# FFN behind a Mamba layer: where sums and rests are computed, in what order products run, where the last down weights lie

**Profiler page.** How to read it: one execution, slowest core, us unless ns; L and a number is a source line. 1 busy time by engine, 2 the same in 40 slices (tenths; PEclk the granted TensorE clock), 3 DMA queues, 4 the chain that set the end, 5 groups by cost and what they waited for, 6 DMA issues and landing times.

```text
span 1636.3 us, 36031 instructions
## 1 busy us (share of the span) xinstructions
PE 1613.7 (99%) x10794; PEld 1286.1 (79%) x10794; DVE 1316.8 (80%) x2033; ACT 1002.2 (61%) x2020; POOL 548.0 (33%) x483
## 2 busy tenths in 40 slices
PE   8999999999999999999999999999999999899998
PEld 6777878787888787878787878787878877687876
DVE  5878887788778877887788778877887789786754
ACT  6557775577557755775577557755775577445421
POOL 2364342234224422442244224422442243235400
PEclk9999999999999999999999999999999999999999
DMA  4247552245225532452255225522552255012101
GB/s 171 88 142 203 141 139 78 75 134 139 79 72 134 140 81 71 135 139 82 69 136 138 83 67 138 139 83 65 139 140 83 60 144 135 14 33 72 64 26 38
DMA packets 75699, 168.13 MB, mean 103 GB/s; under 512 B 15376, under 2 KB 18064, under 8 KB 75536
## 3 DMA queue, kind: packets, MB, share of 16 engines
q1 hardware_dynamic: 75520, 167.05, 36.6%
q10 hardware_dynamic: 144, 0.66, 0.1%
HBM read 157.70 MB, written 9.96 MB: 102 GB/s over the span
## 4 chain that ended last, share of the span: by engine, by line
PE 90%; DVE 3%; POOL 2%; SPq 1%; DMA 1%; issue 1%; ACT 1%; POOLq 0%; ACTq 0%; DVEq 0%
PE ip L1350 46%; PE ip L1526 21%; PE yp L1463 9%; PE tr L1443 3%; PE ip L1629 3%; PE yp L1350 2%; PE df L1568 1%; PE tr L1568 1%; PE yp L1568 1%; PE ip L1568 1%; PE yp L1498 1%; DVE red L1088 0%; POOL x_sums_lo L535 0%; DVE xc L922 0%; DMA w_raw<-bc_pack 0%
## 5 line engine op out<-in xcount | busy, mean ns | idle before, releaser
L1350 PE MATMUL ip<-x_hi,w_hi 128*128 128x512 f32 x1120 | 455.4, 407 | 1.0 <-issue 0.8
L1350 PE MATMUL ip<-x_lo,w_hi 128*128 128x512 f32 x1120 | 444.0, 396 | 0.0
L1350 PE MATMUL ip<-x_hi,w_lo 128*128 128x512 f32 x1120 | 443.4, 396 | 0.0
L660 ACT ACTIVATE df<-cum_i,neg_cum_j 128x256 f32<-128x256 f32 (+3 forms) x1024 | 354.1, 385 | 81.4 <-DVE m_sb L1019 75.6
L922 DVE SCALAR_TENSOR_TENSOR xc<-ip,prm,xc 128x510 f32<-128x510 f32 (+2 forms) x432 | 321.8, 746 | 66.6 <-ACT xc L592 56.1
L418 POOL TENSOR_TENSOR w_lo<-w_raw,w_hi 128x1024 fp32r<-128x1024 f32 x71 | 156.2, 2200 | 364.8 <-ACT w_hi L571 364.8
L1019 DVE SCALAR_TENSOR_TENSOR m_sb<-df,g_sb 128x320 f32<-128x320 f32 x512 | 242.6, 486 | 42.6 <-ACT df L660 32.2
L1350 PEld LDWEIGHTS ip<-x_hi,w_hi 128*128 128x128 f32 x1120 | 210.9, 188 | 58.3 <-issue 12.0
L1350 PEld LDWEIGHTS ip<-x_hi,w_lo 128*128 128x128 f32 x1120 | 210.9, 188 | 51.1
L1350 PEld LDWEIGHTS ip<-x_lo,w_hi 128*128 128x128 f32 x1120 | 211.2, 189 | 45.7
L494 POOL TENSOR_TENSOR work<-work 128x512 f32 (+1 forms) x128 | 163.0, 1294 | 175.9 <-DVE work L1026 175.8
(11 more groups left out here) (216 smaller groups left out, 2245.9 us busy)
## 6 DMA issues: line engine op xcount, KB each, us to landing
cum_i<-cum_scratch SPq DMA_DIRECT2D x512, 160.0 KB, 3.0
w_raw<-in_pack SPq DMA_DIRECT2D x64, 514.5 KB, 4.2
wo_raw<-out_pack SPq DMA_DIRECT2D x64, 257.0 KB, 2.6
w_raw<-gu_pack SPq DMA_DIRECT2D x11, 512.0 KB, 3.6
g_sb<-g_scratch SPq DMA_DIRECT2D x8, 640.0 KB, 5.4
g_scratch<-work SPq DMA_DIRECT2D x7, 640.0 KB, 3.2
w_raw<-bc_pack SPq DMA_DIRECT2D x8, 517.0 KB, 4.2
wo_raw<-down_pack SPq DMA_DIRECT2D x11, 256.0 KB, 2.6
```

Source lines behind the costliest of these rows:

```text
L660: last = act.activation(df[:, u % 2, cols], cum_i[:, q, h, half, cols], ACT.Exp, bias=neg_cum_j[:, 4 * q + c, head])
L1350: last = pe.matmul(bank, r(w[:, par, at:at + P]), r(x), start=(n == 0), stop=(n == 3 * KC - 1))
```

**Starting point.**

| what | before |
|---|---|
| time, median of 3 | 1636.29 us (1636.03 to 1636.9) |
| profiled execution: its time, its span | 1638.11 us, 1636.3 us |
| PE (TensorE matmul) busy | 1613.7 us, 99% of the span |
| DVE (VectorE) busy | 1316.8 us, 80% |
| ACT (ScalarE) busy | 1002.2 us, 61% |
| POOL (GpSimd) busy | 548.0 us, 33% |
| granted TensorE clock, whole span | 0.998 of full speed |
| the FFN's folds, then down | about 1475 to 1566 us, then 1567 to 1630 us of the span |

**Task.**

```python
x = layernorm(x + mamba2(x))          # 4 x 256 tokens, 512 wide; unchanged here
# the FFN, 1376 wide, weights int32 with a scale for each output row
g = einsum('bsh,ih->bsi', x, gate_wq * gate_scale)
u = einsum('bsh,ih->bsi', x, up_wq * up_scale)
x = layernorm(x + einsum('bsi,hi->bsh', g * u, down_wq * down_scale))
```

**Modification.**

- `x_sum_rest` of sum 2 goes from GpSimd to VectorE, behind the weight rest of block 2; GpSimd computes the weight sums of block 3 before the rest of sum 3.
- In each fold the product with x sum 3 is put ahead of the second half of product 0; VectorE waits for five products of the fold where it waited for six.
- The down weights of blocks 8 and 9 go to the odd buffer of `w_hi`/`w_lo`, those of block 10 to the first chunk of `x_hi`/`x_lo`, where all three went to chunks 0 to 2 of `x_hi`/`x_lo`.
- The last fold is taken out of the loops: the scaling and splitting of down weight 8, and the first h split and rest, stand ahead of its products.

```diff
--- before.py
+++ after.py
@@ -191,12 +191,16 @@
         fg_done, fu_done, fg_evac, fh_done = sem("fg_done"), sem("fu_done"), sem("fg_evac"), sem("fh_done")
         f_float, s_sum, s_hi, s_lo = sem("f_float"), sem("s_sum"), sem("s_hi"), sem("s_lo")
         xf_done, t_sum, t_hi, t_lo = sem("xf_done"), sem("t_sum"), sem("t_hi"), sem("t_lo")
+        t_lo_third = sem("t_lo_third")
         prod_done, p1_done, comb_done, h_second = sem("prod_done"), sem("p1_done"), sem("comb_done"), sem("h_second")
         h_hi, h_lo, h_used, fo_done, fo_free = (sem(n) for n in ("h_hi", "h_lo", "h_used", "fo_done", "fo_free"))
 
         def late_down(n):
 
-            return x_hi[:, n - LATE, 0:HID], x_lo[:, n - LATE, 0:HID]
+            if n == FB - 1:
+                return x_hi[:, 0, 0:HID], x_lo[:, 0, 0:HID]
+            o = (n - LATE) * HID
+            return w_hi[:, 1, o:o + HID], w_lo[:, 1, o:o + HID]
 
         def group_loop(engine):
 
@@ -540,10 +544,12 @@
                 pool.tensor_tensor(h_sb[:, n, HALF:TOK], gate_second, up_second, ALU.mult).then_inc(h_second, 1)
 
             weight_sums(N0)
-            for i in range(4):
-                x_sum_rest(i)
+            x_sum_rest(0)
+            x_sum_rest(1)
+            weight_sums(N0 + 1)
+            x_sum_rest(3)
             for n in range(N0, FB):
-                if n + 1 < FB:
+                if N0 + 1 < n + 1 < FB:
                     weight_sums(n + 1)
                 if n > N0:
                     times_second(n - 1)
@@ -847,15 +853,14 @@
             gu_float(N0 + 1)
             act.wait_ge(fsc_done, 1)
             x_sum_round(3)
-            for n in range(N0, FB):
+            for n in range(N0, FB - 1):
                 first_out(n)
                 if n + 1 < FB:
                     gu_round(n + 1)
                     w_sum_round(n + 1)
                 if n + 2 < FB:
                     gu_float(n + 2)
-                if n - N0 < LATE:
-                    down_hi(n - N0, n % 2, wo_hi[:, n - N0, :])
+                down_hi(n - N0, n % 2, wo_hi[:, n - N0, :])
 
             def h_split(t, c, par):
                 nb = min(4, FB - 4 * c)
@@ -866,18 +871,17 @@
                     act.wait_ge(h_used, t * 2 + c // 2)
                 act.copy(r(yt_hi[:, par, 0:nb, :]), h_sb[:, 4 * c:4 * c + nb, bass.ts(t, P)]).then_inc(h_hi, 1)
 
+            first_out(FB - 1)
             act.wait_ge(prod_done, prods(FB - 1, 2))
             act.wait_ge(comb_done, combs(LATE, 0))
-            act.wait_ge(h_second, LATE - N0)
             h_split(0, 0, 0)
+            down_hi(LATE, 0, late_down(LATE)[0])
             h_split(0, 1, 1)
-            act.wait_ge(prod_done, prods(FB - 1, 5))
-            down_hi(LATE, 0, late_down(LATE)[0])
             down_hi(LATE + 1, 1, late_down(LATE + 1)[0])
             act.wait_ge(comb_done, combs(FB, 0))
-            act.wait_ge(h_second, FB - N0)
             h_split(0, 2, 0)
             down_hi(LATE + 2, 0, late_down(LATE + 2)[0])
+            act.wait_ge(h_second, FB - N0)
             for c in range(3):
                 h_split(1, c, (1 + c) % 2)
             with act.Fori(1, TT // 2) as pair:
@@ -1252,6 +1256,9 @@
             w_sum_rest(N0)
             times_up(0, 1)
             gu_lo(N0, 0)
+            dve.wait_ge(t_hi, 3)
+            dve.tensor_tensor(r(x_sum_all(2, True)), x_sum_raw[2].rearrange("p (c t) -> p c t", c=2), x_sum_all(2, False),
+                              ALU.subtract).then_inc(t_lo_third, 1)
             times_up(1, 1)
             dve.wait_ge(dsc_in, 16)
 
@@ -1273,7 +1280,7 @@
                                          ALU.add).then_inc(comb_done, 1)
 
             def products(n):
-                dve.wait_ge(prod_done, prods(n, 6))
+                dve.wait_ge(prod_done, prods(n, 5))
                 dve.wait_ge(p1_done, 2 * (n - N0) + 2)
                 scaled(n, u3, 1, p1_scaled)
                 dve.wait_ge(comb_done, combs(n, 3))
@@ -1285,21 +1292,18 @@
                 dve.wait_ge(comb_done, combs(n, 5))
                 dve.tensor_tensor(h_sb[:, n, 0:HALF], fold_bank(n, 0), up_first, ALU.mult).then_inc(comb_done, 1)
 
-            for n in range(N0, FB):
+            for n in range(N0, FB - 1):
                 if n > N0:
                     second_gate(n - 1)
                 common(n)
-                if n + 1 < FB:
-                    gu_lo(n + 1, (n + 1) % 2)
-                    w_sum_rest(n + 1)
-                    down_scaled(n - N0, n % 2)
-                else:
-                    down_scaled(n - N0, n % 2)
-                    down_scaled(n - N0 + 1, 1 - n % 2)
+                gu_lo(n + 1, (n + 1) % 2)
+                w_sum_rest(n + 1)
+                down_scaled(n - N0, n % 2)
                 products(n)
-                if n - N0 < LATE:
-                    down_lo(n - N0, n % 2, wo_lo[:, n - N0, :], wo_hi[:, n - N0, :])
-            second_gate(FB - 1)
+                down_lo(n - N0, n % 2, wo_lo[:, n - N0, :], wo_hi[:, n - N0, :])
+            second_gate(FB - 2)
+            down_scaled(LATE, 0)
+            common(FB - 1)
 
             def h_rest(t, c, par):
                 nb = min(4, FB - 4 * c)
@@ -1308,8 +1312,11 @@
                                   yt_hi[:, par, 0:nb, :], ALU.subtract).then_inc(h_lo, 1)
 
             h_rest(0, 0, 0)
+            down_lo(LATE, 0, *late_down(LATE)[::-1])
+            products(FB - 1)
+            down_scaled(LATE + 1, 1)
             h_rest(0, 1, 1)
-            down_lo(LATE, 0, *late_down(LATE)[::-1])
+            second_gate(FB - 1)
             down_lo(LATE + 1, 1, *late_down(LATE + 1)[::-1])
             dve.sem_inc(fo_free, 1)
             h_rest(0, 2, 0)
@@ -1595,18 +1602,20 @@
                     pe.wait_ge(comb_done, combs(n - 1, 4))
                     product(n - 1, 2, w_sum(n - 1, 3), x_part(1, 1), False)
                 else:
-                    pe.wait_ge(t_lo, 3)
+                    pe.wait_ge(t_lo, 2)
                 pe.wait_ge(s_lo, n - N0 + 1)
                 product(n, 1, w_sum(n, 1), x_sum(1), True)
                 if n >= N0 + 2:
                     pe.wait_ge(comb_done, combs(n - 1, 1))
                 product(n, 2, w_sum(n, 0), x_sum(0), True)
+                pe.wait_ge(comb_done, combs(n, 2))
+                if n == N0:
+                    pe.wait_ge(t_lo, 3)
+                product(n, 1, w_sum(n, 2), x_sum(3), False)
                 pe.wait_ge(p1_done, 2 * (n - N0) + 2)
                 product(n, 0, w_part(n, 256), x_part(1, 0), False)
-                pe.wait_ge(comb_done, combs(n, 2))
                 if n == N0:
-                    pe.wait_ge(t_lo, 4)
-                product(n, 1, w_sum(n, 2), x_sum(3), False)
+                    pe.wait_ge(t_lo_third, 1)
                 product(n, 3, w_part(n, 768), x_sum(2), True)
 
             for n in range(N0, FB):
```

**Estimate beforehand.** The prediction took TensorE, busy 99% of the span, to bound the kernel. It summed 1.5 us (first fold) and 2.4 us (into down) to 3.9 us, from 1636.3 to 1632.4 us, range 1630.8 to 1634.9 us.

**Outcome.** The edit hardly moved the run time (-0.32%).

| | before | after |
|---|---|---|
| time, median of 7 runs each | 1637.09 us (1636.03 to 1639.35) | 1631.52 us (1630.66 to 1632.26) |
| ratio after / before | | 0.9968, 95% interval 0.9959 to 0.9977 |
| span of the profiled execution | 1636.3 us | 1630.3 us |
| TensorE busy | 1613.7 us | 1612.3 us |

The changed kernel is faster by 0.32%, or 5.2 us by the ratio (3.8 to 6.7 us). The first view is the list of TensorE's waits from 1380 us to the end of the changed kernel: engine and line, what it waited for, total, times, longest.

What follows compares the result with a forecast made beforehand.

Steps and rivals of the forecast that it cites:

- TensorE bounds the kernel, and only its idle time can go: Whole kernel: TensorE busy 99% of the span, matmuls unchanged; only its FFN idle time, together 4.8 us, can go.
- First fold: First FFN fold: with block 3's weight sums put ahead, TensorE idles about 0.6 us instead of 2.1; 1.5 us won.
- The new order of products is worth nothing in the middle folds: Middle folds of the FFN: they show no idle time, so the new order of products wins nothing there.
- Into down: Start of down: the first h rest is ready before the last fold ends, so the 1.38 us of idle time goes.
- The late blocks of down come 2.4 us earlier: Last blocks of down: the last down weight's matmul about 2.4 us before 1574.28, with 0.7 to 1.3 us idle left.
- The two terms: The forecast's gains: 1.5 us in the first fold and 2.4 us into down up to its late blocks.
- The feared loss: All nine folds: VectorE's `common`, needed one product earlier, some 0.5 us late each; 4.5 us lost, 1636.9 us; called unlikely.

**Why the prediction was right, and where its terms were off.**

**The main cause.** The change wins 5.0 us in the FFN, of 1637 us in all, by taking away waits of TensorE, and it lies at two places: 2.0 us in the first of the nine folds, and 2.9 us from the last fold into down. With only the start of the folds and the order of the products changed, the kernel took 1634.62 us, with only the end of the folds changed 1634.69 us, against 1636.42 us for the kernel before on the same chip; with everything changed it took 1631.52 us against 1637.09 us. By the ratios that is 2.3, 1.8 and 5.2 us, each uncertain by 1.5 us. The profiles tell it more sharply: between the first fold and the end each of the two halves wins 2.5 us, and both together 5.0 us. The idle times agree: 2.11, 0.23, 1.38 and 1.30 us before; after, 0.58 us ahead of the late blocks and 0.27 us in the first fold.

**TensorE bounds the kernel, and only its idle time can go.** Right. The matmuls are the same 10794 in both kernels, and the stretch from the first matmul of the late blocks to the end took 62.0 us before and 61.9 us after.

**First fold: the combination was late because the weight sums of block 3 stood behind the last rest of x on GpSimd.** Right. VectorE computes in program order, and its rest of those weight sums stood ahead of its combination of the products. With the sums first, the wait of 2.11 us is gone. The prediction counted 1.5 us for this; it was 2.0 us. Half of the difference is that the wait cost more than its idle time: 2.38 us from start to start of the matmuls around it, the slow restart included, where the prediction took 2.1 us. The other half is that it put 0.6 us of idle time ahead of the product with x sum 3, and 0.27 us were lost there, 0.35 us with the restart. The last rest of x ended 4.3 us after the fold's first matmul where 4.7 us had been reckoned: two of the four sums took 0.64 us and not 0.74, and VectorE's new rest, 1.21 us long, held the first of them up by only about 0.2 us.

**The new order of products is worth nothing in the middle folds.** Right for the middle folds, and in sum it is worth almost nothing. The changed kernel with the old order took 1631.75 us against 1631.52 us. The prediction left out what it does in the two outer folds: it costs 0.34 us in the first, where TensorE comes to a rest that isn't ready, and wins 0.49 us in the last, where VectorE can begin its combination one product earlier.

**Into down: the wait of 1.38 us goes because the first h rest is ready before the last fold ends.** Right: down's first matmul starts 0.24 us after the last product's last one, and 0.23 us when only this h rest, and not the split of down weight 8, was ahead.

**The late blocks of down come 2.4 us earlier.** The mechanism was right and the size was short by 0.5 us. Without the gain of the first fold and of the 1.0 us ahead of the FFN, they came 2.86 us earlier (2.04 in the folds, 0.82 in down's first blocks). The idle time left ahead of them was 0.58 us where 0.7 to 1.3 us were forecast. What the prediction left out is the last fold: there TensorE waited 0.23 us for VectorE in the kernel before, and the new order of products takes that away. With only the start of the folds and the order of the products changed, folds 3 to 10 took 78.25 us instead of 78.75 us; this 0.50 us is what the term was short by. As forecast, the scaling of the last down weight follows the third h rest, and its matmul starts 2.21 us after the scaling, just as before.

**What the early split of down weight 8 does.** The prediction only said that the last weight arrives earlier. It is the early split that does it, because it frees the buffer for the load of weight 10: that load was issued 4.5 us ahead of down's first matmul in the changed kernel, and 2.3 us behind it before, where the scaling waited 0.68 us for it. This wait is most of the 0.82 us won in down's first blocks; the third h rest itself starts only 0.13 us earlier against down's first matmul (3.61 us behind it, before 3.74 us). With that split put back behind the last fold's products, the late blocks waited 2.48 us, more than the 1.30 us of before and 1.89 us later than in the changed kernel, and the kernel took 1635.54 us. Of the 1.89 us, 0.60 us are VectorE's wait for the load. The other 1.29 us are VectorE's queue: with the scaling and the rest of weight 8 ahead of it, and the rests slowed beside GpSimd's product (2.38 us for two that took 1.28 us before), the third h rest starts later. So that run shows what the whole late split costs, and not the load alone. The new places of the late weights have no part in it: with the old places and all else as changed, the kernel took 1632.37 us, and its FFN ran as in the changed kernel within 0.2 us.

**The sum.** Forecast 3.9 us, 1632.4 us; measured 1631.52 us, 5.2 us by the ratio (3.8 to 6.7). The two terms were 0.5 us short each; with what was measured for them they make 2.0 + 2.9 = 4.9 us. The profiled spans differ by 6.0 us, but 1.0 us of that lies ahead of the first fold, whose start moves by 2.5 us between the profiles of kernels with the same TensorE code up to there. The feared loss, VectorE's sum `common` coming late in every fold now that TensorE needs it one product earlier, didn't occur: in a middle fold of the changed kernel this sum ended at 1526.68 us and the product that needs it began at 1527.19 us. That is the margin of 0.5 us that the prediction had reckoned.

**VectorE and GpSimd.** With the rest of x sum 2 left on GpSimd, behind the sums, the kernel took 1632.88 us and ran 0.6 us longer in the FFN than the changed one. There, a VectorE operation that takes 1.21 us alone took 3.42 us, from 1480.11 to 1483.53 us, while GpSimd's rest ran until 1482.45 us: VectorE did its work only behind it. GpSimd's rest took 3.39 us itself where one alone took 2.41 us; a VectorE operation that had begun before it ran until 1480.19 us. The Trainium skill says the same in "SBUF — State Buffer", section "SBUF: two separate sides": VectorE with two inputs in SBUF and a GpSimd operation that reads SBUF share a port pair, and whichever starts first holds it for its whole instruction. The trace agrees with that rule: 1483.53 - 1482.45 = 1.08 us remain for VectorE, close to its 1.21 us. So the gain of the first fold needs the sums ahead of the last rests (1.4 of the 2.0 us) and, for the last 0.6 us, a third rest that isn't on GpSimd.

**What to carry to other kernels.**

Where TensorE is 99% busy, list its few waits one by one, and follow each back through the program order of the engine that releases it: here an early result of one engine stood in line behind work that nobody needed yet, at both ends of a loop that had no waits inside. Each of these waits went by a reordering of a few operations, and the gains of the two places added up. Count such a wait from the start of one matmul to the start of the next: its idle time alone, 2.11 us here, is less than the 2.38 us that it costs. When the last operand of a stage comes by a load, look for what frees its buffer: here the split of another weight set the time of the load, and it stood in front of other work of its engine too.

**What the runs showed of the hardware.**

In the kernel with the split of down weight 8 put back, the wait of 2.48 us ahead of the late blocks cost more than itself: the granted clock was 0.50 for the next 3 us, matmuls took 0.63 us instead of 0.40, and 1.6 us were lost behind the wait. In the kernel before, a wait of 2.11 us in the first fold was followed by matmuls of 0.39 us at a granted clock of 1.00, so a wait of nearly that length was not followed by a lower clock. In the stage ahead of the FFN (kernel before) a wait of 2.01 us was followed by a granted clock of 0.66 over 5 us; there TensorE had been busy for only 3.6 of the 6 us from 1404 to 1410 us. The mean granted clock from 1400 to 1420 us was 0.91 in seven of the eight profiles. In the eighth, of the kernel with the split of down weight 8 put back, it was 1.00, although the code there, the matmuls ahead of the wait and its 2.01 us are the same: from the second matmul behind it on, each took 0.39 to 0.40 us. So neither the length of the last wait nor the kernel's own work ahead of it tells alone what happens; from the wait's end to the last matmuls of the stage the changed kernel took 7.27 us and the one with the split put back 5.72 us, so one execution can lose 1.5 us to the clock where another of the same code loses nothing. What decides it was not tried. The Trainium skill, "TensorE: Matmul & The Clock Gate", section "What's actually happening", states that the lower clock is the default and that activity releases it; the traces agree in the two levels (0.63 and 0.40 us for one matmul) and in the order of idle time, fall and return.

The stretch from 1400 to 1420 us, first in the changed kernel, then in the one with the split put back (the granted clock is the third number from the right):

```profile
1400.00:1420.00 20.00, 17.30 (x71) 13.54 (x71) 15.00 (x21) 9.82 (x13) 3.27 (x5) 0.91 0.00 1
```

```profile
1400.00:1420.00 20.00, 17.28 (x78) 13.39 (x77) 16.45 (x24) 10.82 (x15) 3.65 (x5) 1.00 0.00 1
```
